# A one-core image kernel: the six turns of its attention core, with the work between the two head pairs placed inside them

## The chip, the cores and the metric

One Trainium2 chip, one core of it. The metric is the device time of one execution of the whole program in microseconds (us). The program takes eight images through two layers, one image after the other.

## What is computed

Cut to what matters here, the second layer (the first is a selective scan over 384 channels, four directions and 16 states):

```python
x = x + _L0_conv_ref(_gn(x), ...)                 # layer 0: convolution, selective scan, gate, projection
x = x + _L1_conv_ref(_gn(x), ...)                 # layer 1, below; x is (8, 192, 48, 48), float32

qkv = jnp.einsum('bchw,oc->bohw', x, w_qkv) + b_qkv[None, :, None, None]
qkv = lax.conv_general_dilated(qkv, w_dw, window_strides=(1, 1), padding=((1, 1), (1, 1)), ...) + b_dw
q, k, v = jnp.split(qkv, 3, axis=1)               # each (b, 4 heads, 48, 2304)
q = _l2norm(q, axis=2)
k = _l2norm(k, axis=2)
attn = jnp.einsum('bhdn,bhdm->bhnm', q, k) * temperature[None]
attn = jax.nn.softmax(attn, axis=-1)              # 2304 x 2304 for each head
out = jnp.einsum('bhnm,bhdm->bhdn', attn, v)
out = jnp.einsum('bchw,oc->bohw', out, w_proj) + b_proj[None, :, None, None]
```

Everything is float32.

## The kernel before

A loop of eight iterations, one for each image `b`, runs on every engine. In one iteration stand `front` (projections of the scan), `scan_phase` (the selective scan), `back` (layer norm, gate, output projection) and `attention` (the second layer). The change is in `attention` alone. The order of the work on each engine is the order of the Python code: it is written out by hand, with semaphores between the engines, and no planner decides anything.

**Head pairs.** The four heads are two pairs, `p` = 0 and 1. A pair lies on the 128 partitions, one head on each half (64 partitions, 48 of them channels). `q_v`, `kz` and `v_v` hold q, k and v of both pairs, `vt` holds v transposed, 18 blocks (`MT`) of 128 positions.

**The core of a pair** (TensorE lines 893 to 931, ScalarE 1515 to 1531) is three turns, `c` = 0, 1, 2, of 768 query positions each. A turn has 18 steps `m`. In a step, `scores(m)` (line 908) makes four matmuls of 64 rows by 384 columns into two score slots, each of two PSUM banks; there are three slots, banks 0 to 5, used in rotation. ScalarE (line 1526) takes one exponential of 128x768 out of each slot into one of four buffers `pb`; `values` (line 922) multiplies them with `vt` into banks 6 and 7, which collect the turn's result. TensorE issues `scores(m + 1)` ahead of the two `values` of step m. At the end of a turn ScalarE copies banks 6 and 7 out (line 1530, semaphore `o_ev`), and only then does the code reach `scores(0)` of the next turn. Since `v` carries a row of ones, the sum of the exponentials is among the results.

**Between the pairs** (TensorE lines 873 to 893, ScalarE 1502 to 1514) stands work that the second pair's core needs, or that the first pair's core leaves: `q_norm(1, c)`, six matmuls for the norms of q of pair 1 (line 832), each followed by three ScalarE operations that make the reciprocal root (`root`, lines 1456 to 1460); `k_norms(1)`, 18 matmuls of two columns each (line 839); `transpose_v(1, g)`, 18 transposes of v on TensorE (line 820), copied out by ScalarE (`copy_vt`, line 386); `row_sum(0, c)`, six matmuls that spread the softmax sums of pair 0 over the partitions (line 848), whose reciprocal ScalarE makes as exp(-ln) (`invert_sums`, lines 1473 and 1475), and by which VectorE multiplies (`divide`, line 1169); and `group_sum`, two small matmuls of the group norm of the image after next (line 581).

**VectorE in `attention`** (lines 1156 to 1220): the group norm, the depthwise convolutions of q, k and v for both pairs (`conv_qkv`, lines 349 to 371), the squares of q and k of pair 1 (line 1198), the statistics of the image after next (line 985), then `groupnorm`, `divide`, `scale_q(1)`, `newton_k(1)`, then the three depthwise convolutions of the next image's first layer (`conv_tiles(b + 1)`, lines 1009 to 1018), then the divisions of pair 1 and the last residual (line 1219).

**SP's queue** (lines 528 to 553): it loads the image after next once the convolutions are through, stores it normalized (line 540) when the group norm is through, and then loads the padded images for `conv_tiles` (line 550) when `k_norms(1)` is through.

The order of TensorE at the end of a turn, and of the whole core:

```python
scores(0)
for m in range(MT):
    if m + 1 < MT:
        scores(m + 1)
    values(2 * m)
    values(2 * m + 1)
```

Of the kernel before, what the change touches and what calls it, by code (L numbers as in the profile page):

```python
# [24 lines left out]
ds = bass.ds  # L25
# [71 lines left out]
K_TOP = 16  # L97
UK = 3
# [9 lines left out]
def build(nc, t, out):  # L108
    ctx = ExitStack()
    with ctx:  # L110
# [174 lines left out]
        k_ac = sem("k_ac")  # L285
        qn = sem("qn")
# [95 lines left out]
        def copy_vt(e, b, p, g):  # L382

            n = (min(4 * g + 4, MT) - 4 * g) * 128
            e.wait_ge(vt_mm, b * 10 + (5 * p + g + 1))
            e.activation(vt[:, p, 4 * g:min(4 * g + 4, MT)],
                         ps[:, 3 + g % 2, 0:n].rearrange("p (m c) -> p m c", c=128), ACT.Copy).then_inc(vt_ev, 1)
# [186 lines left out]
        def _(e):  # L574
# [3 lines left out]
            def group_sum(n, step):  # L578

                e.wait_ge(gn_v, n * GN_OPS + (14 + 4 * step))  # L580
                e.matmul(ps[0:CP, 5, 8 * step:8 * step + CT], gmat[:], (gq[:], gmv[:, :, 0])[step == 0],
# [204 lines left out]
            def attention(b):  # L786
# [28 lines left out]
                def transpose_v(p, g):  # L815

                    if g >= 2:
                        e.wait_ge(vt_ev, b * 10 + (5 * p + g - 1))
                    for m in range(4 * g, min(4 * g + 4, MT)):
                        i = e.matmul(ps[:, 3 + g % 2, (m % 4) * 128:(m % 4) * 128 + 128],  # L820
                                     v_v[:, p, m * 128:(m + 1) * 128], ident[:], is_transpose=True)
                    i.then_inc(vt_mm, 1)

                def q_norm(p, c):

                    if c == 0:
                        e.wait_ge(qsq, b * 4 + 2 * p + 1)
                    if p == 0 and c < 2:
                        e.wait_ge(kc_ev, b * 2 + (c + 1))
                    if c >= 2:  # L830
                        e.wait_ge(n_ac, b * 36 + (18 * p + 3 * c - 3))
                    e.matmul(ps[:, c % 2, 0:CH], hones[:], sqq[p][:, c * CH:(c + 1) * CH],
                             start=True, stop=True).then_inc(n_mm, 1)

                def k_norms(p, half):

                    e.wait_ge(qsq, b * 4 + 2 * p + 2)
                    for m in range(MT // 2 * half, MT // 2 * (half + 1)):
                        i = e.matmul(ps[:, 2, 2 * m:2 * m + 2], sqk[p][:, m * 128:(m + 1) * 128], hind[:],
                                     start=True, stop=True)  # L840
                    if half == 1:
                        i.then_inc(n_mm, 1)

                def row_sum(p, c):

                    if c >= 2:
                        e.wait_ge(on, b * 12 + (6 * p + c - 1))
                    e.matmul(ps[:, 6 - 4 * p + c % 2, 0:CH], sum_rows, q_v[:, p, c * CH:(c + 1) * CH],
                             start=True, stop=True).then_inc(r_mm, 1)

                for p in range(PAIRS):
                    if p == 0:
                        for i in range(3):
                            qkv(i)
# [861 lines left out]
```

## Time and profile before

| | |
|---|---|
| runs of the kernel before | 15069.34 us median of three, 15067.81 to 15080.04 |
| the profiled execution | span 15072.9 us, first to last instruction; the page gives no other time of that execution |
| TensorE busy, mean granted clock | 87%, 0.981 |
| VectorE, ScalarE, GpSimd busy | 85%, 73%, 70% |
| of it, exponentials of the core (ScalarE, line 1526) | 1617.8 us |
| scores and values of the core (TensorE, lines 908 and 922) | 1368.9 and 1342.3 us |

How to read it: a page lists groups of instructions by line of the kernel, engine and tensor, `out<-in`, shapes, the count, busy time and mean time of one, and the idle time of the engine just before them with what ended it. A timeline merges neighbouring instructions of one line into one row with start, length and count; a 128x384 float32 matmul has two records in it, and so have the two-column ones, a transpose has one. PEclk is the granted clock of TensorE, 1.00 for 2.4 GHz and 0.50 for 1.2 GHz. The rows shown are of the second image, whose `attention` begins near 3403 us, where no other is named.

### The profile page before, as it was taken

The numbers are of one execution on the slowest core, as the hardware profiler recorded it, in microseconds if no ns is written. First come the engines' busy times: TensorE is split into PE (matmuls) and PEld (weight loads), VectorE is DVE, ScalarE is ACT, GpSimd is POOL, SyncE is SP. The second block draws the span as 40 slices with busy tenths as digits, with TensorE's granted clock in tenths as the row PEclk, the third lists the DMA queues.
The fourth block names the chain that finished last, engine by engine and source line by source line (L and its number), as shares of the span: only waits on it lengthen the run. The fifth ranks groups of instructions, "written<-read, shape, count | busy, mean of one in ns | idle before, by whom it ended". The sixth has DMA issues, their size and how long they took to land.

```text
span 15072.9 us, 238570 instructions
## 1 busy us (share of the span) xinstructions
PE 13109.8 (87%) x61336; PEld 7880.5 (52%) x61336; DVE 12836.0 (85%) x13813; ACT 11077.9 (73%) x22762; POOL 10522.1 (70%) x4198
## 2 busy tenths in 40 slices
PE   6888988889888898888988889888898888988889
PEld 4555455554555545555455554555545555455554
DVE  8999669996799967998589985899849998499984
ACT  5887578875788757886678866788667886678866
POOL 6998069980699807997079970899608996099950
PEclk9999999999999999999999999999999999999999
DMA  3433023430334303343033420334203442043420
GB/s 112 130 129 119 20 94 127 132 109 20 99 129 138 98 20 104 130 138 91 20 113 128 137 85 20 117 129 136 81 20 121 131 134 76 20 129 129 135 69 25
DMA packets 907950, 1468.07 MB, mean 97 GB/s; under 512 B 38912, under 2 KB 891904, under 8 KB 893664
## 3 DMA queue, kind: packets, MB, share of 16 engines
q1 hardware_dynamic: 906560, 1452.37, 30.1%
q8 instruction: 527, 8.63, 0.2%
q14 instruction: 863, 7.07, 0.1%
HBM read 1350.07 MB, written 102.17 MB: 96 GB/s over the span
## 4 chain that ended last, share of the span: by engine, by line
issue 30%; POOL 23%; PE 20%; DVE 18%; DMA 4%; ACT 4%; DVEq 1%; POOLq 0%; SPq 0%; ACTq 0%
POOL area L1583 16%; DVE area L1085 12%; POOL area L1593 5%; PE ps L908 5%; PE ps L922 5%; DMA area<-bc_rows 4%; DVE area L1107 3%; PE ps L697 3%; ACT ps L1375 1%; PE ps L775 1%; DVE area L352 1%; POOL area L1572 1%; PE ps L758 1%; ACT ps L1334 1%; PE ps L684 1%
## 5 line engine op out<-in xcount | busy, mean ns | idle before, releaser
L1085 DVE TENSOR_TENSOR_SCAN area<-ps,hst,area 128x384 f32<-128x384 f32 x9216 | 8600.7, 1007 | 127.3 <-POOL area L1583 66.9
L1583 POOL TENSOR_TENSOR area<-area 128x1152 f32<-128x1152 f32 x3072 | 8004.4, 2641 | 50.3 <-POOL area L1572 42.2
L1375 ACT ACTIVATE ps<-area,a_neg 128x384 f32<-128x384 f32 x9216 | 5287.8, 580 | 1142.7 <-DVE area L1085 1091.6
L697 PE MATMUL ps<-area,ident 128*128 128x384 f32 x12672 | 4590.4, 499 | 844.1 <-POOL area L1593 773.2
L697 PEld LDWEIGHTS ps<-area,ident 128*128 128x128 f32 x12672 | 2271.1, 192 | 2554.3 <-POOL area L1593 970.3
L684 PE MATMUL ps<-ident,area 128*128 128x128 f32 x17280 | 2425.9, 277 | 6.0 <-ACT area L1342 6.0
L1567 POOL TENSOR_TENSOR area<-area,ones 128x2304 f32<-128x2304 f32 x8 | 43.6, 5453 | 3348.3 <-ACT area L1298 3227.7
L1526 ACT ACTIVATE area<-ps,t_neg,area 128x768 f32<-128x768 f32 x1728 | 1617.8, 986 | 922.6 <-PE ps L908 922.6
L684 PEld LDWEIGHTS ps<-ident,area 128*128 128x128 f32 x17280 | 2198.7, 194 | 60.2 <-ACT area L1342 10.9
L1342 ACT ACTIVATE area<-ps,area 128x384 f32<-128x384 f32 x2880 | 1637.3, 569 | 544.3 <-PE ps L675 542.2
L1593 POOL TENSOR_TENSOR area<-area 128x1152 f32<-128x1152 f32 x768 | 2026.2, 2638 | 1.8 <-ACT hst L1318 1.8
L1107 DVE TENSOR_TENSOR area<-area,ps 128x1152 f32<-128x1152 f32 x1344 | 1800.4, 1340 | 13.4 <-ACT ps L1334 12.8
L675 PEld LDWEIGHTS ps<-ident,area 128*128 128x128 f32 x8640 | 1097.6, 142 | 1085.1 <-issue 446.9
L675 PE MATMUL ps<-ident,area 128*128 128x128 f32 x8640 | 1461.9, 279 | 199.1 <-ACT area L1342 192.9
L908 PE MATMUL ps<-area 64*128 64x384 f32 x6912 | 1368.9, 515 | 63.2 <-ACT area L1526 51.6
L922 PE MATMUL ps<-area 128*64 128x384 f32 x6912 | 1342.3, 501 | 0.0
L908 PEld LDWEIGHTS ps<-area 64*128 64x128 f32 x6912 | 602.3, 188 | 810.3 <-ACT area L1526 546.7
L663 PE MATMUL ps<-area,w_dt 128*128 128x384 f32 x1104 | 501.8, 536 | 442.9 <-DVE area L1107 442.6
L922 PEld LDWEIGHTS ps<-area 128*64 128x64 f32 x6912 | 457.5, 136 | 785.6 <-issue 768.2
L1334 ACT ACTIVATE ps<-area 128x384 f32<-128x384 f32 x1344 | 657.5, 489 | 225.1 <-DMA area<-bc_rows 163.8
L352 DVE SCALAR_TENSOR_TENSOR area<-area,w_dw 128x1152 f32<-128x1152 f32 (+1 forms) x640 | 803.0, 1338 | 0.0
L1169 DVE TENSOR_TENSOR area<-area,ps 128x384 f32<-128x384 f32 x96 | 52.2, 552 | 865.1 <-ACT ps L1475 865.1
(139 smaller groups left out, 9976.7 us busy)
## 6 DMA issues: line engine op xcount, KB each, us to landing
area<-bc_rows SPq DMA_DIRECT2D x1536, 768.0 KB, 6.7
xz<-x_normed SPq DMA_DIRECT2D x144, 288.0 KB, 6.2
area<-in_x SPq DMA_DIRECT2D x18, 1728.0 KB, 10.6
area<-x_padded SPq DMA_DIRECT2D x24, 1250.0 KB, 5.7
z_raw<-z_st SPq DMA_DIRECT2D x144, 192.0 KB, 6.2
area<-z_raw SPq DMA_DIRECT2D x8, 3456.0 KB, 15.2
x_padded<-x_st SPq DMA_DIRECT2D x120, 200.0 KB, 7.7
x_normed<-area SPq DMA_DIRECT2D x9, 1728.0 KB, 7.9
```

Of the source, the lines that this page charges most:

```text
L675: i = e.matmul(ps[:, 0, j * 128:(j + 1) * 128], hb[:, n % NH, j, tt * 128:(tt + 1) * 128], ident[:], is_transpose=True)
L684: i = e.matmul(ps[:, 5 + j, tt * 128:(tt + 1) * 128], ht[:, tt, j * 128:(j + 1) * 128], ident[:], start=False, stop=False)
L697: m = e.matmul(ps[:, 5 + j, 0:CH], ident[:], hb[:, i % NH, j], start=i == 0, stop=i == N - 1)
L908: i = e.matmul(ps[:, 2 * ((2 * m + h) % 3) + s, 0:CH], kz[rows, p, m * 128:(m + 1) * 128], q_v[rows, p, c * QC + s * CH:c * QC + (s + 1) * ...
L922: i = e.matmul(ps[64 * h:64 * h + 64, 6 + s, 0:CH], vt[:, p, m, 64 * h:64 * h + 64], pb[:, w % 4, s * CH:(s + 1) * CH], start=m == 0, stop ...
L1085: e.tensor_tensor_scan(rev(hb[:, i % NH, j], k), rev(ps[:, 2 + j, 0:CH], k), rev(dbu[:, i % NH, j], k), hst[:, i, j:j + 1], ALU.mult, ALU. ...
L1107: e.tensor_tensor(hb[:, i % NH], hb[:, i % NH], ps[:, 1:2, 0:CH].broadcast_to([128, J, CH]), ALU.mult).then_inc(hcs, 1)
L1342: e.activation(ht[:, tt], ps[:, 0, 0:CH], ACT.Copy, scale=c_t[:, ds(t + (k % 2 * MT + tt), 1), k // 2 * N + n]).then_inc(turn_cp, 1)
L1375: e.activation(ps[:, 2 + j, 0:CH], dlt[:, par, j], ACT.Exp, scale=a_neg[:, j, k, i:i + 1]).then_inc(da, 1)
L1526: e.activation(pb[:, w % 4].rearrange("p (s l) -> p s l", s=2), ps[:, 2 * (w % 3):2 * (w % 3) + 2, 0:CH], ACT.Exp, scale=ksc[:, p, w:w + 1 ...
L1583: e.tensor_tensor(dbu[:, i % NH], du[:, par], row_b[:, q % 2, i % ROWS:i % ROWS + 1].broadcast_to([128, J, CH]), ALU.mult).then_inc(dbus, 1)
L1593: e.tensor_tensor(hb[:, i % NH], hb[:, i % NH], row_c[:, q % 2, i % ROWS:i % ROWS + 1].broadcast_to([128, J, CH]), ALU.mult).then_inc(hcp, 1)
```

## The change

**One stream.** The six turns `t` (pair `t // 3`, turn `t % 3`) run as one loop on TensorE and ScalarE. At the end of a turn TensorE issues `scores(t + 1, 0)` ahead of the last two `values` of turn t, and ScalarE makes the first two exponentials of turn t + 1 ahead of copying turn t out.

**The work between the pairs** moves into the stream, in three places, each ahead of a `scores`, and written into the three score slots: `norms_of_q` (six matmuls) in turn 1 ahead of step 12, `turn_v` (18 transposes, then the 18 two-column matmuls and one `group_sum`) in turn 2 ahead of step 3, `sums_of_rows` (six matmuls, the other `group_sum`) in turn 3 ahead of step 3.

**VectorE takes it out of the slots** (semaphore `tz`): three operations of 128x768 for the norms, copies of 128x1024 (two) and 128x256 for v, three copies of 128x768 for the sums. `scores` of the same step waits for the first two slots, that of the next step for the third. The sums of pair 0 are inverted by a VectorE `reciprocal` of 128x2304 and one multiplication of that size, ahead of `conv_tiles`.

**ScalarE** loses the 18 `root` operations, the six pairs of `invert_sums` and the five copies of v between the pairs, and gets the logarithm and the exponential of the norms of q as six operations of 128x768 at steps of the stream (`ROOT_AT`), two small ones for k, and the group norm's two.

```diff
+Q_AT, V_AT, R_AT = (1, 12), (2, 3), (3, 3)
+ROOT_AT = {(1, 27): 0, (1, 29): 1, (1, 31): 2, (1, 33): 3, (1, 35): 4, (2, 3): 5}
 # TensorE
+                def free_slot(t, m, k):
+                    e.wait_ge(ex, bases[t] + (2 * m + k + 1))
+                    return 2 * ((2 * m + k) % 3)
+                def norms_of_q(t, m):
+                    e.wait_ge(qsq, b * 4 + 3)
+                    for k in range(3):
+                        bank = free_slot(t, m, k)
+                        q_norm(1, 2 * k, bank)
+                        q_norm(1, 2 * k + 1, bank + 1)
+                def turn_v(t, m):
+                    wait_cv2(e, b, 3)
+                    for k in range(3):
+                        bank = free_slot(t, m, k)
+                        for n in range(8 * k, min(8 * k + 8, MT)):
+                            i = e.matmul(ps[:, bank + n // 4 % 2, (n % 4) * 128:(n % 4) * 128 + 128],
+                                         v_v[:, 1, n * 128:(n + 1) * 128], ident[:], is_transpose=True)
+                        i.then_inc(vt_mm, 1)
+                    k_norms(1, 5)
+                    group_sum(b * 2 + 3, 0)
...
+                    for n, at in enumerate((Q_AT, V_AT, R_AT)):
+                        if (t, m) == at:
+                            e.wait_ge(tz, b * 9 + (3 * n + 2))
+                        if (t, m - 1) == at:
+                            e.wait_ge(tz, b * 9 + (3 * n + 3))
...
+                scores(0, 0)
+                for t in range(6):
+                    for m in range(MT):
+                        if m + 1 < MT:
...
+                            scores(t, m + 1)
+                        elif t < 5:
...
+                            scores(t + 1, 0)
+                        values(t, 2 * m)
+                        values(t, 2 * m + 1)
 # VectorE
-                groupnorm(b * 2 + 3, 0, xf, xf)
-                divide(0, 0)
-                divide(0, 1)
...
+                for k in range(3):
+                    e.wait_ge(r_mm, b * 12 + (2 * k + 2))
...
+                    e.tensor_copy(piece(sqq[1], k), slot(k)[:, :, 0:CH]).then_inc(tz, 1)
+                normalize(b * 2 + 3, 0, xf, xf)
+                e.wait_ge(tz, b * 9 + 9)
+                e.reciprocal(sqq[1], sqq[1]).then_inc(rcp, 1)
+                e.wait_ge(rcp, b + 1)
+                e.tensor_tensor(q_v[:, 0], q_v[:, 0], sqq[1], ALU.mult).then_inc(on, 1)
                 conv_tiles(b + 1)
```

How it moves instructions, at the places of which the prediction speaks (in brackets the semaphores that a row waits on: `ex` counts exponentials, `o_ev` copied turns, `tz` slots taken out, `qsq` squares). TensorE at the end of turn 0, before; L908 are scores, L922 values:

```order
L908 MATMUL ps<-area 128x384 x3
L922 MATMUL ps<-area 64x384 [waits ex]
L922 MATMUL ps<-area 64x384
L915 REGISTER_ALU
L922 MATMUL ps<-area 64x384 [waits ex]
L922 MATMUL ps<-area 64x384
L915 REGISTER_ALU
L922 MATMUL ps<-area 64x384 [waits ex]
L922 MATMUL ps<-area 64x384
L915 REGISTER_ALU
L922 MATMUL ps<-area 64x384 [waits ex]
L922 MATMUL ps<-area 64x384
```

and now, with scores at L930 and values at L942:

```order
L917 ISA
L930 MATMUL ps<-area 128x384 [waits ex]
L930 MATMUL ps<-area 128x384 x3
L938 REGISTER_ALU
L942 MATMUL ps<-area 64x384 [waits ex]
L942 MATMUL ps<-area 64x384
L938 REGISTER_ALU
L942 MATMUL ps<-area 64x384 [waits ex]
L942 MATMUL ps<-area 64x384
L917 REGISTER_ALU
L930 MATMUL ps<-area 128x384 [waits ex]
L930 MATMUL ps<-area 128x384 x3
```

Before, four `values` stand in a row and no `scores`; now the first `scores` of the next turn stand between the two pairs of them.

TensorE in turn 2 now, ahead of step 3, from the second slot on (L898 transposes of v, L839 norms of k, L587 the group norm, L930 the scores of step 3):

```order
L898 MATMUL ps<-ident,area 128x128 [waits ex]
L898 MATMUL ps<-ident,area 128x128 x7
L881 REGISTER_ALU
L898 MATMUL ps<-ident,area 128x128 [waits ex]
L898 MATMUL ps<-ident,area 128x128
L837 REGISTER_ALU
L839 MATMUL ps<-hind,area 128x2 [waits qsq]
L839 MATMUL ps<-hind,area 128x2 x17
L585 ISA
L587 MATMUL ps<-gmv,gmat 96x2 [waits gn_v]
L920 REGISTER_ALU [waits ex]
L930 MATMUL ps<-area 128x384 [waits tz]
```

What stood between the pairs with waits on ScalarE's copies now stands between two steps of a turn, and waits only for slots.

VectorE ahead of `conv_tiles` now (the last L1272 of three takes sums out, L1044 normalizes, L354 is the first convolution):

```order
L1272 COPY area<-ps 128x768 [waits gn_a,r_mm]
L1039 REGISTER_ALU
L1040 SCALAR_TENSOR_TENSOR gnb<-gmean,grs 96x2 [waits gn_a]
L1042 REGISTER_ALU
L1044 TENSOR_SCALAR area<-area,grs,gnb 96x2304 [waits gn_v]
L1044 TENSOR_SCALAR area<-area,grs,gnb 96x2304
L1274 ISA
L1275 RECIPROCAL area<-area 128x2304 [waits tz]
L1277 TENSOR_TENSOR area<-area 128x2304 [waits rcp]
L1278 ISA
L1059 ISA [waits on]
L354 TENSOR_SCALAR area<-area,w_cv,b_cv 128x1152 [waits xi_in0]
```

Before, the normalization came first of these, with six divisions by 128x384 tiles out of PSUM after it.

## Rows read from the trace of the kernel before

**Rows 1.** Groups of instructions by line: the exponentials and the scores, whole run.

```profile
L1526 ACT ACTIVATE area<-ps,t_neg,area 128x768 f32<-128x768 f32 x1728 | 1617.8, 986 | 922.6 <-PE ps L908 922.6
L908 PE MATMUL ps<-area 64*128 64x384 f32 x6912 | 1368.9, 515 | 63.2 <-ACT area L1526 51.6 <-ACT area L1460 11.7
```

**Rows 2.** Timeline of TensorE, inside a turn: start us, us, operation, records.

```profile
3687.08 1.56 PE L908 MATMUL ps<-area 64*128 64x384 f32 x8
...
3690.02 1.56 PE L908 MATMUL ps<-area 64*128 64x384 f32 x8
```

**Rows 3.** Timeline of TensorE, end of turn 0 and start of turn 1.

```profile
3544.69 1.56 PE L908 MATMUL ps<-area 64*128 64x384 f32 x8
...
3549.64 1.56 PE L908 MATMUL ps<-area 64*128 64x384 f32 x8
3552.28 1.56 PE L908 MATMUL ps<-area 64*128 64x384 f32 x8 [1.07 <-ACT area L1526]
```

**Rows 4.** Timeline of ScalarE, the copy at that turn's end; two exponentials inside a turn.

```profile
3549.75 0.82 ACT L1530 ACTIVATE area<-ps 128x768 f32<-128x768 f32 x1 [1.59 <-PE ps L922]
...
3688.68 1.87 ACT L1526 ACTIVATE area<-ps,t_neg,area 128x768 f32<-128x768 f32 x2 [1.06 <-PE ps L908]
```

**Rows 5.** Timeline of TensorE, from the last scores of pair 0 to pair 1's second.

```profile
3653.89 1.56 PE L908 MATMUL ps<-area 64*128 64x384 f32 x8
...
3660.41 1.45 PE L848 MATMUL ps<-area 128*128 128x384 f32 x4
3661.70 0.25 PE L581 MATMUL ps<-gq,gmat 96*96 96x2 f32 x2
...
3684.14 1.56 PE L908 MATMUL ps<-area 64*128 64x384 f32 x8 [1.07 <-ACT area L1526]
```

**Rows 6.** The same place in the third image: the first and the last of those scores.

```profile
5521.04 1.56 PE L908 MATMUL ps<-area 64*128 64x384 f32 x8
...
5548.78 1.56 PE L908 MATMUL ps<-area 64*128 64x384 f32 x8 [1.07 <-ACT area L1526]
```

**Rows 7.** Timeline of TensorE: eight transposes of v, pair 0 of the fourth image.

```profile
7187.21 1.04 PE L820 MATMUL ps<-ident,area 128*128 128x128 f32 x8
```

**Rows 8.** Stretch by stretch: length, TensorE (or all engines) busy, PEclk, DMA share, GB/s.

```profile
3665.00:3666.00 1.00, 1.00 (x12) 1.00 0.00 0
...
3470.00:3471.00 1.00, 1.00 (x2) 0.50 0.00 0
...
3473.00:3474.00 1.00, 1.00 (x5) 1.00 0.00 0
...
3486.00:3487.00 1.00, 1.00 (x9) 0.77 0.00 0
...
3486.80:3500.10 13.30, 10.75 (x37) 6.15 (x38) 9.28 (x13) 4.59 (x7) 0.00 (x0) 0.50 0.01 2
3667.70:3677.70 10.00, 9.83 (x31) 6.90 (x30) 4.00 (x7) 6.99 (x15) 0.00 (x0) 0.50 0.78 249
...
7190.00:7191.00 1.00, 0.86 (x4) 0.49 (x5) 1.00 (x2) 0.69 (x2) 0.00 (x0) 1.00 0.07 16
```

**Rows 9.** Timeline of VectorE: last square, last convolution, first division behind it.

```profile
3563.01 2.56 DVE L1198 TENSOR_TENSOR area<-area 128x2304 f32<-128x2304 f32 x1
...
3738.58 13.39 DVE L352 SCALAR_TENSOR_TENSOR area<-area,w_cv 128x1152 f32<-128x1152 f32 x10
3848.24 0.55 DVE L1169 TENSOR_TENSOR area<-area,ps 128x384 f32<-128x384 f32 x1 [96.27 <-ACT ps L1475]
```

**Rows 10.** Groups by line: durations of like operations, whole run.

```profile
L1119 DVE TENSOR_TENSOR area<-area,ps 128x1152 f32 x48 | 65.0, 1354 | 134.3 <-PE ps L758 134.3
L1198 DVE TENSOR_TENSOR area<-area 128x2304 f32<-128x2304 f32 x16 | 40.9, 2557 | 0.5
L1277 ACT ACTIVATE area<-area 128x384 f32<-128x384 f32 x576 | 296.7, 515 | 0.7
L1085 DVE TENSOR_TENSOR_SCAN area<-ps,hst,area 128x384 f32<-128x384 f32 x9216 | 8600.7, 1007 | 127.3 <-POOL area L1583 66.9 <-ACT ps L1375 34.5 <-PE ps L697 18.0
```

More of the change, by code:

```diff
@@ L826, in q_norm, with row_sum @@
+                def row_sum(p, c, bank):
+                    e.matmul(ps[:, bank, 0:CH], sum_rows, q_v[:, p, c * CH:(c + 1) * CH],
+                             start=True, stop=True).then_inc(r_mm, 1)
+                for i in range(3):
+                    qkv(i)
+                qkv(3)
+                conv_k()
+                wait_cv2(e, b, 0)
+                for g in range(5):
+                    transpose_v(g)
+                qkv(4)
+                for c in range(NC):
                     if c == 0:
-                        e.wait_ge(qsq, b * 4 + 2 * p + 1)
@@ L828, in q_norm @@
-                    if p == 0 and c < 2:
+                        e.wait_ge(qsq, b * 4 + 1)
+                    if c < 2:
                         e.wait_ge(kc_ev, b * 2 + (c + 1))
[L830 to L842, printed above, removed]
@@ new lines, in attention @@
+                    else:
+                        e.wait_ge(n_ac, b * 24 + (3 * c - 3))
+                    q_norm(0, c, c % 2)
+                    e.wait_ge(qk_ev, b * 36 + (6 * 5 + c + 1))
+                    for k in range(CT):
+                        m = e.matmul(ps[:, 6 + c % 2, 0:CH], w_qkv[:, k, 5 * 128:6 * 128],
+                                     xn1[:, k, c * CH:(c + 1) * CH], start=k == 0, stop=k == CT - 1)
+                    m.then_inc(qk_mm, 1)
+                k_norms(0, 2)
@@ new lines, in attention @@
+                e.wait_ge(qk_ev, b * 36 + 36 + 2)
+                e.wait_ge(vt_ev, b * 5 + 5)
+                e.wait_ge(qn, b * 2 + 1)
+                e.wait_ge(k_ac, b * 5 + 3)
+                alone(e)
+                turns = [e.snap(b * 6 + t) for t in range(6)]
+                bases = [e.snap(turn * 36) for turn in turns]
+                def free_slot(t, m, k):
[7 more added lines that the diff above has]
+                        q_norm(1, 2 * k + 1, bank + 1)
@@ new lines, in values @@
+                def values(t, w):
+                    p = t // 3
+                    m, h = divmod(w, 2)
+                    e.wait_ge(ex, bases[t] + (w + 4))
+                    if w == 0:
+                        e.wait_ge(o_ev, turns[t] + 1)
+                    for s in range(2):
+                        i = e.matmul(ps[64 * h:64 * h + 64, 6 + s, 0:CH], vt[:, p, m, 64 * h:64 * h + 64],
+                                     pb[:, w % 4, s * CH:(s + 1) * CH], start=m == 0, stop=m == MT - 1)
+                    i.then_inc(pv, 1)
@@ L1536, in _ @@
+                for c in range(NC):
+                    invert_sums(c)
             with e.Fori(0, NB) as b:
```

351 lines of the change are left out of this document (175 added, 176 removed).

## The prediction

> **What bounds the kernel now.** I went from the table of lines to the core of `attention`, then to the timelines of TensorE and ScalarE at its seams, then to the granted clock, then to VectorE. The exponentials sit idle 922.6 us in 864 waits for the scores, 1.07 us for each pair of them, while the scores wait only 63 us in the whole run [rows 1]: inside the turns TensorE sets the pace and ScalarE has spare time. A step takes 3690.02 - 3687.08 = 2.94 us on TensorE [rows 2]. So an image's core would last 108 steps of 2.94 us if nothing stood between them, and the change can only win what stands between, and pays TensorE's own time for what it puts in.
>
> **What the change removes.** The end of a turn: from the last scores to the second scores of the next turn 3552.28 - 3544.69 = 7.59 us pass [rows 3], where two steps would take 5.88; 1.71 us are lost, four times an image inside the pairs: 6.84 us. In the new order the first scores of the next turn stand ahead of the last two values, as in any other step, and the 1.71 us go. The place between the pairs: from the last scores of pair 0 to the second of pair 1 30.25 us [rows 5], less 5.88: 24.37 us. In two of the eight images it is shorter; the third shows it, 27.74 us [rows 6], less 5.88: 21.86 us. Over the run the seams cost 8 x 6.84 + 6 x 24.37 + 2 x 21.86 = 245 us.
>
> **What comes back as TensorE time in the stream.** Twelve matmuls of 128x384: two take 3661.70 - 3660.41 = 1.29 us back to back [rows 5], so 0.645 each, 7.7 us. Eighteen transposes: eight in 1.04 us [rows 7], 2.3 us. Eighteen two-column matmuls: 12 records, so six of them, in a microsecond at 2.4 GHz [rows 8], 3.0 us. Two group sums at 0.25 us [rows 5], 0.5 us. Together 13.5 us an image, 108 us in all, which leaves 245 - 108 = 137 us.
>
> **Waits that the change adds.** Scores of the step behind a block wait until VectorE has taken out the first two slots. In the blocks of six matmuls TensorE has the third slot's 1.29 us to do meanwhile. VectorE's 128x768 out of PSUM has no row; a 128x1152 one takes 1.35 us [rows 10], so the second slot is free between nothing and a few tenths late. Behind the transposes stand 3.0 us of two-column matmuls, which cover both copies. I take 0.3 us an image, 2 us in all; for the upper end 1 us a block, 24 us in all. Queued behind a waiting scores are the values of the step before, so ScalarE is starved for the same length and no longer. VectorE must be free when the first block comes. Turn 1 will begin one step after the last scores of turn 0 [rows 3], at 3547.6 us, and the block 12 steps later, near 3583 us; VectorE is through its squares at 3565.6 [rows 9]. The statistics of the image after next stand behind the three copies on VectorE and are due only in the next turn.
>
> **ScalarE.** Its twelve long steps of `root` and the inversions leave the seam. Six of 128x768 enter the stream, one in a step; their price lies between 0.52 us (128x384, [rows 10]) and the exponential's 0.99 us [rows 1], under the 1.07 us idle there. So nothing; at the upper end 0.1 us in each of six steps, 5 us in all. The copy of a turn's result, 0.82 us [rows 4], now runs beside 1.5 us of scores, and the values that wait for it come after these: nothing, and if the copy were on the path after all, the whole 1.71 us five times an image, 68 us (a rival below).
>
> **VectorE's tail.** The convolutions for the next image start later: the last sums are in the slots near 3676 us (3547.6, two turns of 52.9, two blocks of 3.9 and 5.8, three steps of 2.94, and 3.9 for the block itself), then come three copies, the normalization, a reciprocal and a multiplication. VectorE stands idle 96.27 us between its last convolution and the first division of pair 1 [rows 9], and the core will end some 15 us earlier; so about 80 us of delay are free. The multiplication is 2.56 us [rows 10]. The reciprocal has no row: by rows it lies between that 2.56 us and the slowest rate there, the scan's 1007 ns for 384 elements, 6.0 us for 2304 [rows 10]. Either is hidden, and so are the later loads of the padded images. The Trainium skill, "VectorE: DVE Perf Modes", section "First, the fixed hardware budget", says that a reciprocal runs an iterative divide with a repeat count of 8; with the 0.96 GHz of its table that is an estimated 19 us, which the idle time covers as well.
>
> **The clock.** TensorE fell to 1.2 GHz during the two-column matmuls ahead of the core (0.77 in the microsecond from 3486, [rows 8]) after dense work and a microsecond of idling, and stayed there 13.3 us; between the pairs it was low for 10.0 us [rows 8]. Both times waits followed. Where dense matmuls follow at once it is short: low at 3470, back at 1.00 by 3473 [rows 8]. At half clock a microsecond of work costs half of one. The 3.0 us of two-column matmuls remain, now with dense scores on both sides, so I expect a fall in most images, low for 3 to 4 us there: 1.7 us an image, 14 us in all. Lower bound nothing; upper bound the 10 us of the seam, 5 us an image, 40 us in all. The transposes I count as work: the granted clock was 1.00 in the microsecond after three microseconds of them [rows 7, 8].
>
> The Trainium skill says otherwise of the transposes: "TensorE: Matmul & The Clock Gate", section "Part 4: PE-mode transpose", has it that transpose mode does not count as busy for the clock. By that rule the thin stretch in turn 2 would be 2.3 us longer. The row above speaks against it, but dense matmuls stood close on both sides there.
>
> **The sum.** 137 - 2 - 14 = 121 us. The profiled span is 15072.9 us, 3.6 us over the median of the runs, 15069.3; I take the gain off the median: **14948 us**, 0.8% less.
>
> **Rivals.**
> 1. *A wait in the slots takes the place of the seam.* VectorE takes slots out one after another, and each block could cost TensorE one slot's copy and its hand-over, 1.35 us and more, instead of tenths. For: in the blocks of six matmuls copy and matmuls are nearly as long. Against: TensorE has the third slot to fill. At 2 us a block it costs 48 us instead of 2: 14994 us. From 5 us a block on, 120 us, the kernel is as it was.
> 2. *The turn ends stay.* If the copy out of banks 6 and 7 or the two exponentials ahead of it are late, the 1.71 us stay at five ends: 68 us less gain, 15016 us. Against: 0.82 us of copy beside 1.5 us of scores.
> 3. *Transposes leave the clock low too.* The thin stretch in turn 2 is then 5.3 us, and the low stretch behind it longer by 2.3 us, 1.2 us an image: 14958 us.
> 4. *Slower: the clock.* Thin work and waits now sit inside the stream, and each block could cost as much as the start of the core does, 13.3 us at half clock [rows 8], 6.65 us lost. Three blocks: 20 us an image, 160 us against the 137: 15092 us. It turns slower from 17 us lost an image, 34 us at 1.2 GHz. Against: two of the blocks are dense, and the low 13.3 us had two waits in them.
> 5. *It changes nothing*, because another engine ends the core. VectorE's 96 us idle [rows 9] speak against it; it needs slots that wait 5 us a block (rival 1) or a reciprocal of some 80 us.
>
> **How the numbers follow.** Forecast 0.67, between 14932 (no fall, no waits: 137 us) and 15001 (24 us of waits, 5 on ScalarE and 40 of clock, 68 us left). Rival 1 0.10, rival 2 0.06, rival 3 0.05, rival 4 0.05, rival 5 0.07. A measurement tells about 0.2%, 30 us, from no change. Faster by more: the forecast, rivals 1 to 3: 0.88. Same: 0.07. Slower: 0.05. The range reaches from 14928 to 15008, past the forecast's bounds and over most of rival 1 and 3.
>
> **What would show it.** In the timeline of TensorE scores must follow each other every 2.94 us across the turn ends; the gaps at the three blocks should be some 3.9, 5.6 to 8 and 4.1 us longer than a step. Before the scores behind a block, an idle time put down to VectorE should be tenths. Low clock should be found behind the two-column matmuls of turn 2 and not at the other blocks. VectorE's idle time ahead of the first division of pair 1 should stay above 40 us. I am wrong if a step beside a `root` operation exceeds 3.1 us, if the gaps at turn ends stay near 5 us, or if the core of an image is shortened by less than 10 us.

## The result, and the profile after

| | before | after |
|---|---|---|
| runs, median | 15069.6 us (15067.81 to 15080.04) | 14948.62 us (14945.94 to 14952.61) |
| profiled span, mean granted clock | 15072.9 us, 0.981 | 14945.6 us, 0.974 |
| TensorE, VectorE, ScalarE busy | 87%, 85%, 73% | 88%, 87%, 73% |

The ratio of the runs is 0.992, interval 0.9906 to 0.9934: faster by 121.0 us, beyond the 0.2% that the prediction set as the bound. One run of mixed_early (experiment 11) took 16132.99 us at a granted clock of 0.801 and is left out of that kernel's median. The lines of the page of the changed kernel that answer to [rows 1], and the new reciprocal:

```profile
L1596 ACT ACTIVATE area<-ps,t_neg,area 128x768 f32<-128x768 f32 x1728 | 1617.7, 986 | 971.1 <-PE ps L930 971.1
...
L930 PE MATMUL ps<-area 64*128 64x384 f32 x6912 | 1374.1, 517 | 20.1 <-ACT area L1530 11.5
...
L1275 DVE RECIPROCAL area<-area 128x2304 f32<-128x2304 f32 x8 | 116.3, 14542 | 0.0
```

The exponentials still wait for scores; the scores' own wait fell from 63.2 to 20.1 us. Now TensorE through the three blocks of the second image (start, length, operation, records), which answers to [rows 2, 3, 5]:

```profile
3526.10 1.56 PE L930 MATMUL ps<-area 64*128 64x384 f32 x8
...
3529.04 1.56 PE L930 MATMUL ps<-area 64*128 64x384 f32 x8
...
3564.30 1.56 PE L930 MATMUL ps<-area 64*128 64x384 f32 x8
...
3567.24 4.14 PE L832 MATMUL ps<-area,hones 128*128 128x384 f32 x12
3571.30 1.56 PE L930 MATMUL ps<-area 64*128 64x384 f32 x8
...
3594.81 1.56 PE L930 MATMUL ps<-area 64*128 64x384 f32 x8
...
3597.75 2.19 PE L898 MATMUL ps<-ident,area 128*128 128x128 f32 x18
3599.77 4.08 PE L839 MATMUL ps<-hind,area 128*128 128x2 f32 x36
3603.71 0.31 PE L587 MATMUL ps<-gmv,gmat 96*96 96x2 f32 x2
3603.95 2.67 PE L930 MATMUL ps<-area 64*128 64x384 f32 x8
3606.55 2.05 PE L942 MATMUL ps<-area 128*64 128x384 f32 x8
3608.53 1.56 PE L930 MATMUL ps<-area 64*128 64x384 f32 x8
...
3655.54 1.56 PE L930 MATMUL ps<-area 64*128 64x384 f32 x8
...
3658.48 4.14 PE L845 MATMUL ps<-area 128*128 128x384 f32 x12
3662.45 0.25 PE L587 MATMUL ps<-gq,gmat 96*96 96x2 f32 x2
3662.64 1.56 PE L930 MATMUL ps<-area 64*128 64x384 f32 x8
```

The first two rows are ordinary steps, 2.94 us apart; in no image does a turn end show a longer distance. The block of q's norms makes 3571.30 - 3564.30 = 7.00 us between scores, 4.06 over a step; the transposes 9.14 and behind them a step of 4.58, together 7.84 over two steps; the row sums 7.10, 4.16 over a step. No row of scores there has an idle time; in the first block, VectorE's copy of the second slot, for which the scores at 3571.30 wait, is through at 3571.08:

```profile
3570.12 0.96 DVE L1251 TENSOR_SCALAR area<-ps 128x768 f32<-128x768 f32 x1 [0.33 <-PE ps L832]
```

Behind the transposes, 2.67 and 2.05 us in place of 1.56 and 1.52 show the lower clock behind the two-column matmuls, and so does the view stretch by stretch (as [rows 8]: length, busy time of the engines, granted clock):

```profile
3603.00:3604.00 1.00, 1.00 (x12) 0.98 (x11) 0.00 (x0) 0.00 (x0) 0.00 (x0) 1.00 0.00 0
3604.00:3605.00 1.00, 1.00 (x5) 0.59 (x6) 0.73 (x5) 0.00 (x0) 0.00 (x0) 0.63 0.00 0
3605.00:3606.00 1.00, 1.00 (x6) 0.34 (x2) 0.77 (x1) 0.00 (x0) 0.00 (x0) 0.50 0.03 8
```

Each of the eight images has this one fall inside its core, 3.41 us in the records, besides the low stretch at its start that the kernel before has too. The mean granted clock of the run went down all the same: the records show 78 us at 1.2 GHz in the cores (134 before), but 688 us outside them (443 before), where the time nevertheless became shorter by 11 us (below). VectorE, as [rows 9]: the first copy out of the sums' slots, the reciprocal, the last convolution, the first division:

```profile
3660.08 0.96 DVE L1272 COPY area<-ps 128x768 f32<-128x768 f32 x1 [44.03 <-PE ps L845]
...
3666.94 14.54 DVE L1275 RECIPROCAL area<-area 128x2304 f32<-128x2304 f32 x1
...
3731.59 21.36 DVE L357 SCALAR_TENSOR_TENSOR area<-area,w_cv 128x1152 f32<-128x1152 f32 x16
3817.44 0.56 DVE L1211 TENSOR_TENSOR area<-area,ps 128x384 f32<-128x384 f32 x1 [64.49 <-ACT ps L1563]
```

ScalarE beside one of the six new long steps (logarithm and exponential of the norms):

```profile
3575.84 1.87 ACT L1596 ACTIVATE area<-ps,t_neg,area 128x768 f32<-128x768 f32 x2 [1.07 <-PE ps L930]
3577.60 0.93 ACT L1543 ACTIVATE area<-area,stiny 128x768 f32<-128x768 f32 x1
3578.77 1.87 ACT L1596 ACTIVATE area<-ps,t_neg,area 128x768 f32<-128x768 f32 x2 [0.24 <-PE ps L930]
```

It takes 0.93 us of the 1.07 that stood idle, and the exponential behind it still waits 0.24 us for TensorE.

**Where the time went, by place.** I split each profiled span into the cores of the eight images (first scores to last values, less what the first two distances between scores exceed two steps) and everything else:

| kernel | cores, us | outside, us | span, us | median less before's on the same chip, us |
|---|---|---|---|---|
| before | 2800.1 | 12272.8 | 15072.9 | |
| changed | 2684.0 | 12261.6 | 14945.6 | -121.0 |
| changed, profiled once more | 2683.7 | 12259.6 | 14943.3 | -118.1 |

116.1 of the 127.3 us are in the cores, as the gaps say: 245 us of seams before [rows 3, 5, 6], 8 x (4.07 + 7.84 + 4.16) = 128.6 now, so 116.4. The other 11 are outside; 6 of them are only how these two executions stand to the medians (127.3 us between the spans, 121.0 between the medians).

### The profile page after: what moved, and what is told of

Its sections match the earlier page's. It is cut to its first block, busy times and chain, and to the rows that moved or that the text cites. A ratio compares the mean times of both kernels' runs of the same rounds, so it can differ in the third digit from the quotient of the medians.

```text
span 14945.6 us, 238162 instructions
## 1 busy us (share of the span) xinstructions
PE 13159.5 (88%) x61336; PEld 7912.0 (53%) x61336; DVE 13016.3 (87%) x13861; ACT 10965.2 (73%) x22522; POOL 10521.9 (70%) x4198
## 4 chain that ended last, share of the span: by engine, by line
issue 28%; PE 23%; POOL 21%; DVE 18%; ACT 4%; DMA 4%; DVEq 1%; POOLq 0%; ACTq 0%; SPq 0%
POOL area L1671 15%; DVE area L1127 12%; POOL area L1681 5%; PE ps L930 5%; PE ps L942 5%; PE ps L703 5%; DMA area<-bc_rows 3%; DVE area L1149 3%; ACT ps L1445 2%; PE ps L781 1%; PE ps L805 1%; DVE area L357 1%; POOL area L1660 1%; ACT ps L1404 1%; PE ps L764 1%
## 5 line engine op out<-in xcount | busy, mean ns | idle before, releaser
L703 PE MATMUL ps<-area,ident 128*128 128x384 f32 x12672 | 4692.0, 508 | 725.2 <-POOL area L1681 641.5
L703 PEld LDWEIGHTS ps<-area,ident 128*128 128x128 f32 x12672 | 2314.4, 196 | 2455.1 <-POOL area L1681 836.0
L930 PE MATMUL ps<-area 64*128 64x384 f32 x6912 | 1374.1, 517 | 20.1 <-ACT area L1530 11.5
L942 PE MATMUL ps<-area 128*64 128x384 f32 x6912 | 1324.0, 501 | 0.0
L930 PEld LDWEIGHTS ps<-area 64*128 64x128 f32 x6912 | 603.4, 188 | 758.4 <-ACT area L1596 498.1
L942 PEld LDWEIGHTS ps<-area 128*64 128x64 f32 x6912 | 442.3, 137 | 780.5 <-issue 777.4
L725 PE MATMUL ps<-xz,w_in 96*128 96x384 f32 x1152 | 445.1, 509 | 162.3 <-DVE area L1149 162.2
```

What stands on the lines that cost most here:

```text
L703: m = e.matmul(ps[:, 5 + j, 0:CH], ident[:], hb[:, i % NH, j], start=i == 0, stop=i == N - 1)
L930: i = e.matmul(ps[:, 2 * ((2 * m + h) % 3) + s, 0:CH], kz[rows, p, m * 128:(m + 1) * 128], q_v[rows, p, c * QC + s * CH:c * QC + (s + 1) * ...
L942: i = e.matmul(ps[64 * h:64 * h + 64, 6 + s, 0:CH], vt[:, p, m, 64 * h:64 * h + 64], pb[:, w % 4, s * CH:(s + 1) * CH], start=m == 0, stop ...
```

## The experiments

The runs were made on three chips; the kernel before took 15070.58 us on the first (the first four kernels below), 15062.98 on the second (the next four) and 15064.08 on the third. So each is given by its ratio and by its distance from before on its own chip; the changed kernel lies 118 to 121 us below, by the runs of the result and by those on the third chip. Beside the first eight kernels it was not run, so for them a few us more or less than it are not told apart.

**1. ends_only: one part alone.** The kernel before with the turns of one pair joined and the place between the pairs as it was.

```diff
-                        scores(0)
+                    scores(0, 0)
                     for c in range(3):
...
+                            elif c < 2:
+                                scores(c + 1, 0)
+                            values(c, 2 * m)
```

> The kernel before with one part of the change: the turns of a pair are joined at their ends, the work between the pairs stays where it was. Theory (the turn ends cost 1.71 us each and go entirely): four ends in eight images, 55 us faster than before, 15014 us; scores follow each other every 2.94 us across the ends. Rival (the copy out of banks 6 and 7 keeps the next turn's first values waiting): under 15 us faster, and an idle time of TensorE put down to the copy. If the part between the pairs were all that counts, no change.

15013.44 us, ratio 0.9964 (0.995 to 0.9977), 57 us below before. The copy of a turn (first row, ScalarE) lies beside scores, and the scores keep their step across it:

```profile
3539.92 0.81 ACT L1541 ACTIVATE area<-ps 128x768 f32<-128x768 f32 x1
```

```profile
3536.56 1.56 PE L907 MATMUL ps<-area 64*128 64x384 f32 x8
...
3539.50 1.56 PE L907 MATMUL ps<-area 64*128 64x384 f32 x8
```

So rival 2 falls, and the turn ends are worth what [rows 3] gave: the cores are 59.4 us shorter than before, 54.7 of them for four ends at 1.71 us, and some 5 because the place between the pairs came in its shorter form [rows 6] in four images instead of two.

**2. seam_only: the other part alone.** The changed kernel with each turn's scores ahead of the next turn taken back behind its last values, and the copy ahead of the exponentials.

```diff
                         values(t, 2 * m)
                         values(t, 2 * m + 1)
+                    if t < 5:
...
+                        scores(t + 1, 0)
```

> The changed kernel without the joined ends: the work between the pairs is in the slots, but each turn ends with its values, and the next turn's first scores come behind them. Theory (both parts add up): five ends at 1.71 us in eight images come back, 68 us slower than the changed kernel, 15017 us. Rival (the slots alone make the gain, the ends are hidden behind them): within 15 us of 14949.

15026.85 us, ratio 0.9971 (0.996 to 0.9982), 44 us below before. Five distances of 4.95 us in each image are back, as the rows of TensorE show:

```profile
3539.81 3.53 PE L942 MATMUL ps<-area 128*64 128x384 f32 x16
3543.27 1.56 PE L930 MATMUL ps<-area 64*128 64x384 f32 x8
3545.90 1.56 PE L930 MATMUL ps<-area 64*128 64x384 f32 x8 [1.07 <-ACT area L1596]
```

In the cores that costs 2752.3 - 2684.0 = 68.3 us, just what was expected: 1.71 us an end, as in ends_only. The miss is outside them, 11 us (12272.9 against 12261.6). The two parts add up in the cores; why the time outside moved is not shown.

**3. k_spread: the thin work in small pieces.** The 18 two-column matmuls leave turn 2's block and stand three at a time ahead of six other steps.

```diff
+K_STEPS = ((1, 13), (1, 14), (1, 16), (1, 17), (2, 1), (2, 2))
...
-                    k_norms(1, 5)
                     group_sum(b * 2 + 3, 0)
```

> The changed kernel with the 18 two-column matmuls for the norms of k taken out of the block in turn 2 and given three at a time to six steps ahead of it (columns of bank 5 that the scores leave free). Theory (the two-column matmuls in a row pull the clock down): granted clock 1.00 through turn 2, the two gaps there shrink from 7.8 to about 2.7 us over a step, the steps with three of them grow by 0.5 us each, 12 to 17 us faster than the changed kernel, 14934 us. Rival (the transposes do not count for the clock, or any block in the stream pulls it down): the clock still falls in turn 2, and the time stays within 5 us of 14949.

14953.37 us, ratio 0.9922 (0.9908 to 0.9935), 117 us below before: no gain. The clock did stay at 1.00 through turn 2. But three matmuls lengthen a step from 2.94 to 3.70 us, 0.25 each:

```profile
3587.61 0.83 PE L932 MATMUL ps<-hind,area 128*128 128x2 f32 x6
3588.37 1.56 PE L939 MATMUL ps<-area 64*128 64x384 f32 x8
```

and behind the transposes the copies of VectorE now lie bare: 6.48 us between scores, 3.54 over a step, where transposes and group sum need some 2.3. The scores there wait 1.26 us for VectorE's copies:

```profile
3605.18 1.56 PE L939 MATMUL ps<-area 64*128 64x384 f32 x8 [1.26 <-DVE area L1266]
```

Six such pieces and this gap make 4.56 + 3.54 = 8.10 us an image against the 7.84 of the changed kernel. The two-column matmuls had been the copies' cover.

**4. turns_twice: the rule on transposes.** k_spread with each transpose made twice, so that some 4 us of transposes stand there and nothing thin behind them.

```diff
-                        for n in range(8 * k, min(8 * k + 8, MT)):
+                        for n in [n for n in range(8 * k, min(8 * k + 8, MT)) for _ in range(2)]:
```

> As the run before, and each transpose of v in turn 2 is made twice, with the same result, so that a stretch of 4.6 us holds transposes alone. Theory (transposes count as work for the clock): granted clock 1.00 through turn 2, 18 more transposes at 0.13 us in eight images, 19 us slower than the run before. Rival (transposes do not count): the clock falls behind or in that stretch, and the time is 30 to 50 us above the run before.

14973.05 us, ratio 0.9935 (0.9922 to 0.9949), 20 us above k_spread; 12 of these are the gap, now 7.97 us (1.49 more an image and not the 2.3 expected), and the rest is not in the cores: that the sum came out at the expected 19 is partly chance. TensorE, and the granted clock inside and behind the transposes:

```profile
3603.66 4.15 PE L899 MATMUL ps<-ident,area 128*128 128x128 f32 x36
...
3608.69 1.56 PE L939 MATMUL ps<-area 64*128 64x384 f32 x8 [0.79 <-DVE area L1266]
```

```profile
3606.00:3607.00 1.00, 1.00 (x12) 1.00 (x11) 0.89 (x1) 0.00 (x0) 0.00 (x0) 1.00 0.00 0
...
3608.70:3609.70 1.00, 1.00 (x6) 0.68 (x8) 0.81 (x6) 0.00 (x0) 0.00 (x0) 1.00 0.00 0
```

The clock stays at 2.4 GHz, although 0.79 us of idling follow the transposes. The Trainium skill, "TensorE: Matmul & The Clock Gate", section "Part 4: PE-mode transpose", lets transposes not count as busy for the clock. This run does not bear that out, and rival 3 falls.

**5. k_halves: nine and nine.** Half of the two-column matmuls stay as cover behind the transposes, half go into turn 1's block ahead of its last matmul.

```diff
                         q_norm(1, 2 * k, bank)
+                        if k == 2:
+                            half_k(0)
                         q_norm(1, 2 * k + 1, bank + 1)
...
-                    k_norms(1, 5)
+                    half_k(1).then_inc(n_mm, 1)
```

> The changed kernel with the 18 two-column matmuls in two runs of nine: one among the dense matmuls of the block in turn 1, ahead of its last, one behind the transposes in turn 2. Theory after the run k_spread (in a row they cost some 0.18 us each, and 0.25 us where three stand alone between scores; nine behind the transposes also cover VectorE's second copy, which was bare there; the clock stays where the thin stretch is short): granted clock 1.00 through turns 1 and 2, the three blocks together 14 us over the steps of an image instead of 16.1, 14 to 17 us faster than the changed kernel, 14933 us, give or take 8 us by how many images start their core with the longer of its two forms. Rival (any nine in a row pull the clock down): a fall in both turns, 14950 us or above.

14941.17 us, ratio 0.9919 (0.9905 to 0.9932), 122 us below before: as the changed kernel. Neither the theory nor the rival came: there is one fall an image, and it only moved: behind turn 1's nine in six images (9.02 and 4.58 us between scores), behind turn 2's in two, 3.41 us in each case. The scores behind turn 1's nine, in the second image, at the lower clock:

```profile
3572.03 2.84 PE L940 MATMUL ps<-area 64*128 64x384 f32 x8
```

The cores take 2684.0 us, to the tenth those of the changed kernel.

**6. early_scores: the start of the core.** The norms of k of pair 0 go into bank 5, and the first scores no longer wait for their reciprocal root.

```diff
-                k_norms(0, 2)
+                k_norms(0, 5)
...
-                e.wait_ge(k_ac, b * 5 + 3)
```

> The changed kernel with the norms of k of pair 0 written into bank 5 instead of bank 2, so that the first scores of the core need not wait until ScalarE has read them. Theory (that wait of 1.4 us delays the whole core): 10 to 16 us faster than the changed kernel, 14936 us. Rival (the first exponentials wait for k's scale in any case, and the scores were never late): within 5 us of 14949.

14948.78 us, ratio 0.9925 (0.9912 to 0.9939), 114 us below before: no gain over the changed kernel. The wait is gone: before these scores stood 1.44 us of idling in the changed kernel, none here.

```profile
3469.83 4.18 PE L839 MATMUL ps<-hind,area 128*128 128x2 f32 x36
3475.45 2.93 PE L930 MATMUL ps<-area 64*128 64x384 f32 x8 [1.44 <-ACT area L1530]
```

```profile
3469.51 5.17 PE L839 MATMUL ps<-hind,area 128*128 128x2 f32 x36 [0.99 <-DVE area L1239]
3474.60 2.93 PE L929 MATMUL ps<-area 64*128 64x384 f32 x8
```

(the first fence is the changed kernel, the second this one). But the two-column matmuls ahead of the scores, which ran at 2.4 GHz in the changed kernel, now end at 1.2 GHz (0.74 granted in the microsecond from 3472, 0.50 from 3473; 5.17 us in place of 4.18), and two images had a fall of 6.83 instead of 3.41 us in turn 2. In the profiled execution, the fastest of the five and 6 us below their median, the time outside the cores is 8 us shorter and the cores are 3 us longer.

**7. halves_early: 5 and 6 together.**

> Both edits of the two runs before together. Theory: their gains add, 14920 us, 26 to 32 us faster than the changed kernel. Rival (the start sets how the clock falls, so they do not add): the better of the two.

14923.72 us (14922.4 to 14927.3), ratio 0.9909 (0.9893 to 0.9924), 139 us below before and so about 20 below the changed kernel. It is the best of the kernels run. But the theory, that the gains add, is not borne out: neither edit alone had a gain to add. The clock in the core falls in three images only (behind turn 1's nine, as in k_halves); in the other five the same nine pass without it. The third image is one of these:

```profile
5410.72 3.49 PE L832 MATMUL ps<-area,hones 128*128 128x384 f32 x10
5414.05 2.07 PE L887 MATMUL ps<-hind,area 128*128 128x2 f32 x18
5415.98 0.89 PE L832 MATMUL ps<-area,hones 128*128 128x384 f32 x2
5416.80 1.56 PE L939 MATMUL ps<-area 64*128 64x384 f32 x8
```

The scores behind take 1.56 us, the length at 2.4 GHz. 8.3 us of the gain are in the cores (five falls at 1.64 us), 17 outside. The thin block is the same as in k_halves, so whether the clock falls there also hangs on something else. In the three images with the fall the clock is back at 2.4 GHz 3.4 to 3.6 us behind the core's first scores, in the other five 7.4 to 8.2 us behind; but in k_halves an image with 9.4 us has the fall. On what it hangs stays open.

**8. seven_inversions: VectorE's cover.** The reciprocal seven times over.

```diff
-                e.reciprocal(sqq[1], sqq[1]).then_inc(rcp, 1)
-                e.wait_ge(rcp, b + 1)
+                for i in range(7):
+                    e.reciprocal(sqq[1], sqq[1]).then_inc(rcp, 1)
+                    e.wait_ge(rcp, b * 7 + (i + 1))
```

> The changed kernel with the reciprocal of the sums made seven times in a row on VectorE (each undoes the one before, the result is the same up to rounding). In the changed kernel's trace one takes 14.54 us and VectorE then idles 64.5 us ahead of the first division of pair 1. Theory (that idle time is the cover of all that VectorE got): six more take 87.2 us, 22.7 us over the cover in each of eight images, 182 us slower than the changed kernel, 15131 us. Rival (something else hides less, such as the loads of the padded images or the next image's front): clearly more than 182 us; or, if VectorE's tail is off the path altogether, no change.

15157.05 us, ratio 1.0063 (1.0049 to 1.0076), 94 us above before, so 212 to 215 above the changed kernel. The cores are unchanged (2684.1 us), all of it is outside. VectorE, then TensorE at its first division behind:

```profile
3694.75 102.07 DVE L1276 RECIPROCAL area<-area 128x2304 f32<-128x2304 f32 x7
```

```profile
3868.80 1.65 PE L845 MATMUL ps<-area 128*128 128x384 f32 x2 [23.96 <-DVE area L1211]
```

Six more cost 6 x 14.54 = 87.2 us and 64.5 were free (the division's row of the changed kernel), so 22.7 us an image were expected. TensorE waits 23.96 us here and 1.02 us at this place in the changed kernel, so 22.94 us came on top. After so long a wait the clock is low up to 3874.1: the first row sum takes 1.65 us, about twice the 0.81 at 2.4 GHz, and the stretch up to the second row sum 2.6 us more than in the changed kernel. Together that is 25.6 us in this image; the time outside the cores grew by 26.3 us an image on average. The cover was as deep as read; what the expectation lacked is the clock behind the wait.

**9. slots_twice: the room of rival 1.** Each 128x768 copy out of the slots made twice.

```diff
+                    e.tensor_copy(piece(sqq[1], k), slot(k)[:, :, 0:CH]).then_inc(dup, 1)
+                    e.wait_ge(dup, b * 6 + (3 + k + 1))
                     e.tensor_copy(piece(sqq[1], k), slot(k)[:, :, 0:CH]).then_inc(tz, 1)
```

> The changed kernel with VectorE's six copies of 768 elements out of the score slots (q norms, group sums of the reciprocals) each made twice, one behind the other. It asks how much room the first rival of the prediction (scores wait for a slot) had. Theory: a copy takes 0.96 us, so the first slot is free some 2.2 us behind its last matmul instead of 1.2, at about 3570.8 where the next scores begin at 3571.30 in the second image; the second and third slot are free at about 3572.9 and 3574.9 and are wanted a step (2.94) and two steps after 3571.30. So nothing waits: the gaps stay 4.1 and 4.2 over a step, the time stays within 10 us of the changed kernel's (14949). Rival: the scores behind each block wait for the slots, 1.0 to 1.5 us at two blocks of each image, +16 to +24 us, about 14970.

14988.26 us, ratio 0.9951 (0.9939 to 0.9964), 42 us above the changed kernel: my theory was wrong here and the rival right. The scores behind a block wait for two slots, not for one, as the diff in the section on the change says, and the second copy out of the second slot ends at 3576.93:

```profile
3571.53 4.14 PE L833 MATMUL ps<-area,hones 128*128 128x384 f32 x12
3576.98 1.56 PE L931 MATMUL ps<-area 64*128 64x384 f32 x8 [1.32 <-DVE area L1254]
...
3605.45 5.04 PE L840 MATMUL ps<-hind,area 128*128 128x2 f32 x36
```

1.38 and 1.29 us at two blocks make 21 us in all; and the clock in turn 2, where nothing was edited, is low for 6.83 us instead of 3.41 (the two-column matmuls take 5.04 instead of 4.08 us), another 13 us; the cores take 34.7 us more than in changed_again, the rest is outside. So the changed kernel stands close to this edge: there the second copy ends about 0.2 us before its scores start.

**10. k_mixed: six by six between dense matmuls.** The thin matmuls stand six behind each four matmuls of q's norms.

```diff
+                        if k == 0:
+                            e.wait_ge(qsq, b * 4 + 4)
+                        for n in range(6):
+                            i = e.matmul(ps[:, bank + 1, CH + 2 * n:CH + 2 * n + 2],
```

> The changed kernel with the 18 two-column matmuls of k's norms taken from behind the transposes and put six behind each four dense matmuls of the block of q's norms; their sums are read by three small VectorE operations. Theory (the clock falls behind nine to eighteen thin matmuls in a row, not behind six with 1.4 us of dense work on both sides): the clock stays at 1.00 through turns 1 and 2; the block of q's norms has a gap of 4.1 + 18 x 0.18 = 7.3 us over a step, the block of transposes 3.5 (as in k_spread, where VectorE's copies lie bare), the third 4.2, 15.0 in all where the changed kernel has 16.1: 8 to 9 us less with as many images in the long form of the start as it, 14940. Rival: six thin ones bring the clock down all the same, 3.41 us an image, which takes the gain away and more: 14965.

14946.13 us, ratio 0.9921 (0.9908 to 0.9934), 118 us below before: the changed kernel again. The clock holds, as the theory had it; the whole block at 2.4 GHz:

```profile
3567.00:3576.00 9.00, 9.00 (x56) 6.87 (x56) 2.90 (x6) 0.50 (x1) 0.00 (x0) 1.00 0.01 2
```

But 18 matmuls lengthen the block by 11.03 - 7.01 = 4.02 us, 0.22 each, not by the 3.2 I took, and the copies behind the transposes lie bare as in k_spread. The gaps sum to 8.09 + 3.54 + 4.16 = 15.79 us against 16.07: 2 us in all.

**11. mixed_early: 10 and 6 together.**

> k_mixed and early_scores together: the thin matmuls six by six between the dense ones of the block of q's norms, and pair 0's norms of k in a bank of their own, so that the first scores don't wait for their root. Theory: k_mixed's 8 to 9 us, and the start in its short form in most images as in halves_early (10 to 15 us): 14924, at or below halves_early's 14923.7. Rival: the start's form goes by chance as it did in early_scores alone, and the two give 14940.

14945.85 us, ratio 0.9921 (0.9908 to 0.9934), 118 us below before. No gain, nearer to the rival; all eight images start in a long form (4.0 and then 4.7 to 4.9 us between scores). The time outside the cores is 12261.9 us, that of the changed kernel.

**12. changed_again.**

> The changed kernel as it is, on the chip of these runs: the measure for the three others, and a second profile of the two forms of the start. Both theories expect 14949 within 10 us, and the sum of the three gaps at 16.1 us an image with the clock down 3.41 us in each at the block of transposes; the number of images with the long form of the start (four of eight in the first profile) may differ.

14945.99 us, ratio 0.9922 (0.9909 to 0.9935). Here no image had the long form of the start (4.0 and then 5.5 us between the first scores), four had it in the first profile, and the time is the same. So the 2.6 us that the expectations above allow for each long start are no loss here: in the changed kernel an image with the long form starts its core 2.6 us earlier, and ends it at the same moment. That reading of mine, on which the sizes expected of k_halves and halves_early partly rested, falls for this kernel. It does not fall for all: in k_spread three images with a long start begin no earlier and end 1853.0 to 1853.1 us after the image before, the short ones 1850.1 to 1850.4. Those 8 us or so count as time outside its cores, which is 7 us longer than the changed kernel's.

## Why the prediction was right, point by point

**The time**: 14948 forecast, 14948.62 measured. The mechanism is the one named: TensorE's order set the core, both parts of the change were tried alone, and in the cores they add up. That it is right to a microsecond is luck; two sizes were off and cancel.

**What the blocks cost.** 15.5 us an image were forecast (13.5 of work, 0.3 of waits, 1.7 of clock), 16.07 found. The term that was too small is the 18 two-column matmuls: 3.0 us, counted from the records in one microsecond [rows 8]; they run from 3599.77 to 3603.71, 3.94 us, 0.22 each. The count was misread: of its 12 records three had begun before that microsecond and only reach into it; nine begin in it, one every 0.11 us. The row of these nine matmuls in the kernel before would have given 0.23 each:

```profile
3664.17 2.07 PE L839 MATMUL ps<-hind,area 128*128 128x2 f32 x18
```

The dense blocks were right within 0.2 us (3.9 and 4.1 forecast, 4.07 and 4.16 found), the transposes within 0.3 (2.3 against 2.0 up to the next start). The cores therefore won 116 us and not 121.

**What was not in the sum.** 11 us between the spans came from outside the cores, 5 of them left between the medians. I had put nothing there, and no run shows where they come from; they make up for the 5 us by which the cores won less than forecast.

**Waits.** Taken as 0.3 us, none shown at the blocks; the copy's end at 3571.08 ahead of scores at 3571.30 and slots_twice show that this held by about 0.2 us, so rival 1 was nearer than its "tenths" sound.

**The clock.** One fall an image, behind the two-column matmuls of turn 2 and nowhere else, 3.41 us low, 1.64 lost: as forecast (3 to 4 and 1.7). Rival 4 needed 34 us at 1.2 GHz. Transposes as work: right, by turns_twice; the three microseconds of them [rows 7, 8] had two pauses of 0.28 and 0.20 us in them.

**ScalarE** costs nothing, as forecast. **VectorE's tail**: the reciprocal took 14.54 us, outside both of my bounds (2.56 and 6.0) and under the 19 us that I estimated from the Trainium skill, "VectorE: DVE Perf Modes", section "First, the fixed hardware budget". It cost nothing since the cover was 64.5 us, which seven_inversions confirms. Of the 32 us by which VectorE's idle time shrank (96.27 to 64.49), 12 are this reciprocal beyond the multiplication's rate that I gave as the lower end.

**What I would have been wrong by** did not come: steps beside a `root` stay at 2.94 us, turn ends show no gap, and the core of an image is shorter by 15 us (354.0 to 339.1 us in the second image).

## What to carry to other kernels

Where one engine sets a steady step, count what stands between the steps: its own work stays, its waits go, and the gain is the difference. Small work that looks like a cost may be the cover of another engine's copies; before moving it, ask what lies bare once it has gone (k_spread, k_mixed). And keep the account of the part that was changed apart from the rest of the span: here the change of the cores could be added up from the distances between scores in every run, even where the forecast of it was off, while the time outside them drifted by up to 13 us without an edit there.

## What the runs showed that I had not expected

A float32 reciprocal of 128x2304 on VectorE takes 14.54 us, 5.7 times the 2.56 us of a multiplication of the same size.

A matmul of two columns on 128x128 weights takes 0.22 us in rows of six to eighteen and 0.25 us in threes. TensorE's clock fell to 1.2 GHz behind 18 of them in a row in all eight images, behind one of the two runs of nine in each of k_halves' images, behind one of them in three of halves_early's, and never behind three or six with dense matmuls about them, nor during 4 us of transposes.

The time from one image's end of core to the next is remarkably round. In the changed kernel it is 1849.9 to 1850.1 us for all seven, and the same 1850.0 in changed_again, k_halves, k_mixed and mixed_early; turns_twice has 1853.4 to 1853.5, slots_twice 1853.4 to 1853.5 or 1856.7 to 1857.0, seam_only 1860.1 to 1860.6. These values lie about 3.4 us or a multiple of it apart, as long as the shortest stretches at 1.2 GHz in the records. Not all kernels show it: ends_only has 1858.1 and 1859.0 by turns, early_scores 1847.5 to 1851.8, halves_early 1845.7 to 1847.7, and k_spread 1850.1 to 1850.4 or 1853.0 to 1853.1. A round that moves only in such steps would explain why savings of a microsecond or two vanished and why halves_early won more than its parts. That the falls of the clock between the cores do this is only argued, and no run tests it. How much low clock there is does not set the round: in changed_again 75 to 93 us between two cores are at 1.2 GHz and every round takes 1850.0 to 1850.1, in turns_twice 35 to 49 us and every round takes 1853.4 or 1853.5. Where a small saving is lost stays open.
